# Loading the first activations and k's weights as f32 on SyncE, with the cast on VectorE and ScalarE

**Profile.** How to read it: one execution, slowest core, us unless ns; L and a number is a source line. 1 busy time by engine, 2 the same in 40 slices (tenths; PEclk the granted TensorE clock), 3 DMA queues, 4 the chain that set the end, 5 groups by cost and what they waited for, 6 DMA issues and landing times.

```text
span 1535.9 us, 22650 instructions; the slowest of 8 cores (1531.8 to 1535.9 us)
## 1 busy us (share of the span) xinstructions
PE 1510.5 (98%) x8428; PEld 706.8 (46%) x8428; DVE 482.1 (31%) x837; ACT 392.6 (26%) x619; POOL 178.6 (12%) x164
## 2 busy tenths in 40 slices
PE   7999999999999999999999999999999999999998
PEld 3445454544545444444444444444444444444443
DVE  1455656565565532121121121122112212112112
ACT  1133342333434442121121121122112112112111
POOL 3023222222222210000000000000000000000001
PEclk9999999999999999999999999999999999999999
DMA  9978774665656687120030030011012012001001
GB/s 139 187 135 170 158 153 114 135 143 126 152 114 138 165 217 261 48 62 1 29 82 1 8 93 10 1 69 42 1 57 54 1 42 69 1 21 63 0 1 55
DMA packets 75627, 127.33 MB, mean 83 GB/s; under 512 B 12032, under 2 KB 43776, under 8 KB 74496
## 3 DMA queue, kind: packets, MB, share of 16 engines
q1 hardware_dynamic: 64704, 89.44, 19.7%
q0 software_dynamic: 10672, 36.18, 15.6%
q10 hardware_dynamic: 144, 0.26, 0.0%
HBM read 120.59 MB, written 48.23 MB: 110 GB/s over the span
## 4 chain that ended last, share of the span: by engine, by line
PE 94%; DMA 3%; POOL 1%; SPq 1%; DVE 1%; ACT 1%; issue 0%; POOLq 0%; DVEq 0%; ACTq 0%
PE ps L298 22%; PE ps L283 22%; PE ps L404 21%; PE ps L241 12%; PE ps L375 7%; PE ps L248 7%; DMA wv_bf<-wv 2%; PE ps L324 1%; PE ps L347 1%; PE ps L339 1%; SPq L817 1%; PE ps L393 1%; PE ps L364 1%; DMA xr<-x 0%; POOL wqa_bf L755 0%
## 5 line engine op out<-in xcount | busy, mean ns | idle before, releaser
L298 PE MATMUL ps<-x_fm,wgu 128*128 128x512 bf16 x1536 | 362.9, 379 | 1.2 <-ACT silu_s L642 1.2
L283 PE MATMUL ps<-x_fm,wgu 128*128 128x512 bf16 x1536 | 362.8, 379 | 0.0
L404 PE MATMUL ps<-wd_bf,h_fm 128*128 128x512 bf16 x1488 | 322.5, 379 | 0.0
L460 DVE TENSOR_TENSOR h_fm<-silu_s,ps 128x512 bf16<-128x512 bf16 x192 | 132.1, 688 | 491.7 <-PE ps L298 456.4
L642 ACT ACTIVATE silu_s<-ps 128x512 bf16<-128x512 f32 x192 | 114.7, 597 | 481.2 <-PE ps L283 481.0
L283 PEld LDWEIGHTS ps<-x_fm,wgu 128*128 128x128 bf16 x1536 | 150.3, 98 | 181.2
L298 PEld LDWEIGHTS ps<-x_fm,wgu 128*128 128x128 bf16 x1536 | 149.9, 98 | 182.0 <-issue 1.3
L404 PEld LDWEIGHTS ps<-wd_bf,h_fm 128*128 128x128 bf16 x1488 | 145.6, 98 | 175.5
L655 ACT ACTIVATE sqs<-h1f 128x1024 bf16<-128x1024 f32 x63 | 66.5, 1055 | 396.3 <-DVE h1f L511 288.1
L748 POOL TENSOR_SCALAR h1f<-h1f,stats 128x1024 f32<-128x1024 f32 x31 | 37.0, 1194 | 907.5 <-DVE stats L564 907.5
L375 PE MATMUL ps<-wo_bf,y_fm 128*128 128x512 bf16 x512 | 115.9, 379 | 0.7 <-DMA wo_bf<-wo 0.7
(11 more groups left out here) (76 smaller groups left out, 726.5 us busy)
## 6 DMA issues: line engine op xcount, KB each, us to landing
xr<-x SPq DMA_DIRECT2D x32, 512.0 KB, 4.7
out<-h1f SPq DMA_DIRECT2D x31, 512.0 KB, 2.6
x1t_scr<-x_tm SPq DMA_DIRECT2D x32, 256.0 KB, 4.8
x1y_scr<-x1y SPq DMA_DIRECT2D x32, 256.0 KB, 3.3
wgu_scr<-wgu POOLq DMA_DIRECT2D x16, 512.0 KB, 7.0
x_fm<-x1y_scr SPq DMA_DIRECT2D x32, 256.0 KB, 5.3
wgu<-wgu_scr SPq DMA_DIRECT2D x4, 2048.0 KB, 16.6
x_in<-x1t_scr SPq DMA_DIRECT2D x32, 256.0 KB, 2.6
```

The lines of the kernel that those rows point to most:

```text
L283: ins = e.matmul(ps[:, b, :], pairs[hc // 4][:, 0, kc, (hc % 4) * P:(hc % 4 + 1) * P], x1_fm[:, f % 2, :, kc, :], start=(kc == 0), stop=(k ...
L298: ins = e.matmul(ps[:, b, :], pairs[hc // 4][:, 1, kc, (hc % 4) * P:(hc % 4 + 1) * P], x1_fm[:, f % 2, :, kc, :], start=(kc == 0), stop=(k ...
L404: ins = e.matmul(ps[:, b + n2, :], h_fm[:, hc, cc * P:(cc + 1) * P], wd[:, hc, n2 * 512:(n2 + 1) * 512], start=(hc == 0), stop=(hc == H3C ...
L460: e.tensor_tensor(h_fm[:, hc, :], silu_s[:, n % 2, :], ps[:, up_bank(f, hc), :], ALU.mult).then_inc(sem["h"], 1)
```

**Starting point.**

| what | value |
|---|---|
| timed executions, us | 1537.93, 1770.23, 1844.91 (median 1770.23) |
| profiled execution, its own time, us | 1537.76 |
| its span on the slowest core (core 3), us | 1535.9 |
| spans of the eight cores, us | 1531.8 to 1535.9 |
| TensorE matmul busy, us (share of the span) | 1510.5 (98%) |
| VectorE busy, us | 482.1 (31%) |
| ScalarE busy, us | 392.6 (26%) |
| chain that ended last, by engine | PE 94%, DMA 3%, each other under 2% |

**Computes.**

```python
x = L0_attn_x                                    # (16, 2048, 1024) f32
qkv = x @ Wqkv_w.T + Wqkv_b                      # 16 heads of 64
q, k, v = ...                                    # k scaled by 1/sqrt(64)
scores = einsum('bhld,bhmd->bhlm', q, k)
y = einsum('bhlm,bhmd->bhld', scores * causal, v)     # linear attention, no softmax
x = layernorm(x + y @ out_w.T + out_b)
h = silu(x @ wg.T) * (x @ wu.T)                  # wg, wu, wd: int32 in -127..127, times 1/127
x = layernorm(x + h @ wd.T)                      # hidden 3072
```

**Change tried.** x's first tile and k's weights are loaded by SyncE as f32 into two staging tiles, `x32` and `w32`, which lie where the first two pairs of gate and up weights and `wo` will be. VectorE casts x and the first quarter of each slice of k's weights to bf16, ScalarE the other three quarters. The first projections wait for the casts. GpSimd holds q's weights back until the fifth slice of k's weights has landed, and `wo` until all the casts are done. In the loop over the chunks, ScalarE's copy of k for the next chunk moves from the end of the iteration to the place after the third dense group.

```diff
-    pairs[0], _ = at("wgu0", [P, 2, DC, 512], BF16)
+    pairs[0], base = at("wgu0", [P, 2, DC, 512], BF16)
+    x32 = put("x32", [P, DC, 512], F32, base)
+    w32 = put("w32", [P, DC, D], F32, base + 16384)
...
             def first_projections():
                 for kc in range(DC):
-                    if kc % 2 == 0:
-                        e.wait_ge(sem["xs%d" % (kc // 2)], 16)
-                    e.wait_ge(sem["wqa%d" % kc], 16)
+                    e.wait_ge(sem["castd"], 2 * kc + 2)
+                    e.wait_ge(sem["casta"], kc + 1)
...
             e.memset(S_sb[:], 0.0).then_inc(sem["zero"], 1)
+            for kc in range(DC):
+                if kc % 2 == 0:
+                    e.wait_ge(sem["xs%d" % (kc // 2)], 16)
+                e.tensor_copy(x_fm[:, 0, kc, :], x32[:, kc, :]).then_inc(sem["castd"], 1)
+                e.wait_ge(sem["wqa%d" % kc], 16)
+                e.tensor_copy(wqa[:, kc, 0:2, :].rearrange("p a n -> p (a n)"),
+                              w32[:, kc, 0:256]).then_inc(sem["castd"], 1)
...
+            for kc in range(DC):
+                e.wait_ge(sem["wqa%d" % kc], 16)
+                e.activation(wqa[:, kc, 2:8, :].rearrange("p a n -> p (a n)"), w32[:, kc, 256:],
+                             AF.Copy).then_inc(sem["casta"], 1)
...
                 fill(G, 2)
+                if G + 1 < CHUNKS and (G + 1) % 16 < 15:
+                    k_tokens(G + 1)
                 fill(G, 4)
                 square(G)
...
-                if G + 1 < CHUNKS and (G + 1) % 16 < 15:
-                    k_tokens(G + 1)
...
-            for st in range(4):
-                e.dma_start(out=x_fm[:, 0, 2 * st:2 * st + 2, :], in_=xT_h[0][:, 2 * st:2 * st + 2, :],
-                            max_dma_last_dim=8192).then_inc(sem["xs%d" % st], 16)
-                for kc in (2 * st, 2 * st + 1):
-                    e.dma_start(out=wqa[:, kc, :, :], in_=wqa_h[kc],
-                                max_dma_last_dim=8192).then_inc(sem["wqa%d" % kc], 16)
...
+            e.wait_ge(sem["wqa4"], 16)
             for j in range(4):
                 e.dma_start(out=wqb[:, j, :, :], in_=wqb_h[j],
...
             load_x_fm(1)
+            e.wait_ge(sem["castd"], 2 * DC)
+            e.wait_ge(sem["casta"], DC)
             for n2 in range(2):
                 e.dma_start(out=wo[:, n2, :, :], in_=wo_h[n2],
...
-            e.dma_start(out=cols[:], in_=cols_h).then_inc(sem["cols"], 16)
+            for st in range(4):
+                e.dma_start(out=x32[:, 2 * st:2 * st + 2, :], in_=xT_h[0][:, 2 * st:2 * st + 2, :],
+                            ).then_inc(sem["xs%d" % st], 16)
+                for kc in (2 * st, 2 * st + 1):
+                    e.dma_start(out=w32[:, kc, :], in_=wqa_h[kc]).then_inc(sem["wqa%d" % kc], 16)
+                if st == 0:
+                    e.dma_start(out=cols[:], in_=cols_h).then_inc(sem["cols"], 16)
             move_k(0)
             move_k(1)
```

More of the change, by code:

```diff
@@ L38 @@
     "lf0", "lf1", "lt0", "lt1", "lt2", "lt3", "out0", "out1", "out2",
-    "proj", "aev", "dev", "kscale", "sc", "mask", "y", "yev", "S", "Sev", "kz", "kl0", "kl1", "ktev",
+    "proj", "aev", "dev", "kscale", "casta", "castd", "sc", "mask", "y", "yev", "S", "Sev", "kz", "kl0", "kl1", "ktev",
     "op", "xob", "res", "sq", "mean", "var", "sqrt", "rstd", "ln", "x1y",
```

**Estimate beforehand.** The prediction took TensorE, busy 98% of the span, as the bound. From 1537.8 us it took 4 to 5 us, about 4 for the first loads and 0.5 for k's copy, predicting 1533 us, between 1527 and 1541.

**Effect.** Change in run time: -0.21%.

The changed kernel took 1535.97 us (median of 14 executions, the lowest 1533.22) against 1539.06 us for the kernel before in the same rounds; the ratio is 0.9979, with a 95% interval of 0.9971 to 0.9988, so about 3.2 us less. Executions of over 1600 us, of either kernel, are ones in which the cores of a die were granted a lower clock, and the ratio leaves them out. The profiled execution took 1533.72 us. Its cores span 1526.7 to 1532.2 us, on average 1529.5 where the kernel before had 1534.1.

The account below looks back on a forecast made before the run.

Parts of the forecast that it names:

- The term that carried the sum: First loads at the kernel's start: about 4 us off the first projections, most of it staying as later weights come earlier.
- the term put at 0.5 us: ScalarE's order in the chunk loop: moving k's copy gives about 0.5 us; TensorE waited 1.6 us for it in 130 us.
- The step that failed: First loads: written as f32 without a cast, the 6.3 MB take about 18 to 20 us instead of 24.
- the copy fits before ScalarE's next evacuation of a bank: Chunk loop: k's copy in its new place fits before ScalarE's next evacuation; the move gives about 0.5 us.
- The way to be slower: First loads: f32 lands at only 150 to 195 GB/s, 6.3 MB take 32 to 42 us, time about 1550 us.
- The bound: Whole span: TensorE is busy 1510.5 us, 98%, so any change of loads can give back at most 25 us.

**Why the prediction was right, and where its reason was wrong.**

The time and the direction came out as forecast: about 3.2 us less (ratio 0.9979, interval 0.9971 to 0.9988) where 4.8 were predicted, inside the range. That the number fits is luck. The term that carried the sum, 4 us for the first loads, gave nothing by itself, and the term put at 0.5 us, the new place of ScalarE's copy of k, was worth several times as much.

The main cause is that TensorE no longer waits for that copy, since it moved from the end of the iteration to the place behind the third dense group. With the copy put back and the f32 loads and casts kept, the whole gain was gone: 0.9999 of the time before (0.9990 to 1.0008). With the move alone, and the first two 2 MB gate and up loads put into later chunks so that transfers do not lag, the kernel took 0.9974 of the time before; with those late loads alone it took 0.9993. The difference is 2.9 us. In the kernel as it was, with those loads early, the move alone gave only 0.6 to 1.4 us, so in the change as it stands part of the gain came only with the two parts together.

- **The step that failed: f32 would land in 18 to 20 us instead of 24 and take 4 us off the first projections, and most of it would stay.** The f32 loads and casts alone gave no time (0.9999). The prediction took peaks of 309 and 357 GB/s, later in the trace, as the rate of an f32 landing; at the 300 GB/s that it had itself worked out as read, the 6.3 MB take 21 us whatever lands. With the transfer engines to themselves (q's weights held until all of k's had landed) the same loads landed at 299 GB/s, and their last slice came at 24.4 to 27.1 us: the same bytes are read, at about the 300 GB/s at which the casting transfers read them. Twice as many bytes landed in the same time, so the landing had not been the limit. In the changed kernel, where q's weights run beside, the last slice came at 26.0 to 30.0 us, and a cast of 0.84 us on ScalarE behind it; the first projections ended at 31.2 us on average over the cores, 1.2 us later than before. The Trainium skill, "HBM Reference", section "Specifications (TRN2)", says that two cores share one memory domain and that each gets about 358 GB/s with both streaming; the 299 measured here, with all eight cores reading, lies under that.

- **The term that was mis-sized: moving k's copy is worth about 0.5 us.** It measured 2.9 us where transfers do not lag. The term was read from the first 130 us, where TensorE waited once, 1.6 us, for the copy. Two more waits of 1.6 us stood near 526 and 544 us, outside that view, where two table loads of 1.28 us each stand ahead of the copy in ScalarE's order. All three go, and waits of 0.4 to 0.8 us take their place. Behind the waits of chunk 1 the granted clock also fell on three of the eight cores, the slowest one among them, which cost that core another 1.6 us. The Trainium skill, "ScalarE: Activation LUTs", section "What ACT_TABLE_LOAD costs", gives about 1283 ns for such a load; the trace agrees, with 1.28 us. The drain of about 1380 ns that the section adds to each switch does not show here: the instruction behind the load at 524.25 us began at 525.54.

- **What was missed: the copy's new place can block.** That the copy fits before ScalarE's next evacuation of a bank, as the prediction said, holds only if k's blocks have arrived. Near 146 us they had not, on the cores whose transfers lag behind the first two gate and up loads: ScalarE stood up to 10.7 us at the copy, and TensorE waited up to 4.7 us for the bank that ScalarE should have emptied. So the copy alone, with the early loads, gave only 0.9991 and 0.9996 in two runs. With those two loads in later chunks the wait was gone and the gain was there.

- **What the f32 loads add beside the copy stays open.** In the same rounds the whole change stood at 0.9984 and the copy alone at 0.9996; the single times differ by 1.7 us on average (0.6 to 2.9), so beside the early gate and up loads the f32 loads did add something. With the late gate and up loads it was 0.9967 and 0.9974, within each other's intervals. The longest wait for a bank near 146 us was 1.71 and 3.13 us in two profiles of the whole change, and 3.55 and 4.65 us in two of the copy alone. That the f32 loads shorten this wait would fit, but it is argued and not shown.

- **The way to be slower: f32 landing at no more than 150 to 195 GB/s written.** It did not happen: in the changed kernel 5.24 MB landed between the first slice (8.77 us) and the last (30.00 us) on the slowest core, 247 GB/s written, with q's weights landing beside them at the end.

- **The bound held.** TensorE was busy for 98% of the span, which left 25 us or 1.7% to win, so no gain here could reach 2%, and the chance of 0.96 for staying within 2% was well placed.

**What to carry to other kernels.**

A plain f32 load with a cast on an engine replaced a casting transfer without gain of its own here: both read the same f32 bytes at about 300 GB/s. Compare the bytes read, not those landed. Where a compute engine waits for a copy, look for that wait over the whole span, above all where another function table is loaded ahead of it: here the first 130 us showed one such wait of three. And an instruction that waits for a transfer, put ahead of an evacuation on the same engine, turns the transfer's lateness into a wait of TensorE: move it only together with the traffic that makes it late.

**What the runs showed of the hardware that was not expected.**

Of each pair of cores (0 and 1, 2 and 3, 4 and 5, 6 and 7) one lagged in the first loads. In the changed kernel's profile the last slice of k's weights was there at 29.2 to 30.0 us on cores 0, 3, 5 and 7 and at 26.0 to 26.9 us on cores 1, 2, 4 and 6; with q's weights held back it was 26.1 to 27.1 us on one of each pair and 24.4 to 25.3 us on the other. Which one lags changes from run to run. The waits for a bank of 2 us and more near 146 us, too, came on one core of a pair at most (cores 0, 3 and 5; 1, 3 and 4; 2 and 4, in three profiles). The Trainium skill, "HBM Reference", section "Specifications (TRN2)", says that a pair shares its domain's bandwidth; the traces show that the two cores did not get equal parts at the same time.

The granted clock can fall behind waits that seem short. In the kernel before, a core that had been busy for 1.58 of 4 us went on at 0.51 and 0.64 of full speed, though five other cores with the same wait for k's copy stayed at 1.00. In a run with k's copy moved alone a wait of 4.65 us was followed by 0.50 (1.2 GHz) over two stretches of 2 us. By the timeline such a fall cost 1.6 us at the first place, as much as the wait for k's copy itself, and 2.7 us at the second, where the matmuls from 149.24 to 155.61 us took 6.37 us and take 3.65 at the pace of the chunks at full clock.
